# Gated cross-attention and mixture-of-experts block: router operands in three bf16 parts turned by DMA, and TensorE's attention and shared-expert loops written out

## The edit

- The rows of the second norm are split in three bf16 parts: ScalarE writes the first and the second, GpSimd subtracts each from the float32 rows. A transposing DMA turns all three (`xT2`) into a place of their own. TensorE's f32 transposes and ScalarE's copy of them are gone.
- The router weights are split in three bf16 parts once. One batch's router product is twelve bf16 matmuls of 24 columns (three parts of the rows times four feature tiles, against all three parts of the router) instead of four f32 products of 8 columns; VectorE adds the three groups of 8 columns in steps 7 and 0 of a group, where ScalarE copied 8 columns before.
- The splits run in steps 2 to 4 of a group instead of 4 and 5, the store and the DMA turn in steps 5 and 6.
- On TensorE the attention loop and the loop of the shared MLP are written out; the other engines keep theirs.
- The shared MLP's gate and up product of tile 22 stands before the last two down products of the experts.
- The turned load of the fourth group of tokens (`load_xs(3)`) is issued as four pieces in steps 6, 10, 14 and 18 of the experts, and the load into `y_sb` after them in step 20; every `load_xs` is four pieces.

```diff
...
         table_sb = words(4 * P)
-        router_sb = words(KT * E)
+        router_sb = words(KT * E).rearrange("p (t e) -> p t e", t=KT)
+        router_w = halves(words(KT * 3 * E // 2)).rearrange("p (t w e) -> p t w e", t=KT, w=3)
         gate_sb = words(2)
...
         xn2 = words(2 * D).rearrange("p (b n) -> p b n", b=2)
-        xT32 = words(2 * D).rearrange("p (b n) -> p b n", b=2)
-        xn2_rows = [halves(words(D)).rearrange("p (l n) -> p l n", l=2) for _ in range(2)]
+        xn2_rows = [halves(words(3 * D // 2)).rearrange("p (l n) -> p l n", l=3) for _ in range(2)]
+        xT2 = [halves(k_region[:, 4096 + i * 768:4096 + (i + 1) * 768]).rearrange("p (l t n) -> p l t n", l=3, t=KT)
+               for i in range(2)]
         stats = words(4 * 6).rearrange("p (c n) -> p c n", c=4)
...
         pr_mm, pr_hi, pr_lo = sem("pr_mm"), sem("pr_hi"), sem("pr_lo")
-        l2_mm, l2_up, xn2_lo = sem("l2_mm"), sem("l2_up"), sem("xn2_lo")
+        xn2_rest, xn2_mid, xn2_lo = sem("xn2_rest"), sem("xn2_mid"), sem("xn2_lo")
+        xT2_in, router_split = [sem("xT2_in0"), sem("xT2_in1")], sem("router_split")
         xn1_hi, xn1_lo = sem("xn1_hi"), sem("xn1_lo")
...
-        def run_experts(eng, step, first=0):
+        def run_experts(eng, step, first=0, last=NS + 3):
             for k in range(first, 6):
...
                     step(k, it)
-            for k in range(6 + 6 * TPX, NS + 3):
+            for k in range(6 + 6 * TPX, last):
                 step(k, None)
...
                             sp.dma_start(x1[:, b % 2, :], x[at(b, 4, it)]).then_inc(xres_in[b % 2], 16)
-                if m in (6, 7):
-                    b = 2 * (k // 8 - 1) + m - 6
+                if m in (5, 6):
+                    b = 2 * (k // 8 - 1) + m - 5
                     if within(b, NB):
...
                         sp.dma_start(xn2_b[at(b, 4, it)],
-                                     xn2_rows[b % 2].rearrange("p l n -> p (l n)")).then_inc(xn2_out[b % 2], 16)
+                                     xn2_rows[b % 2][:, 0:2, :].rearrange("p l n -> p (l n)"))\
+                            .then_inc(xn2_out[b % 2], 16)
+                        sp.dma_start_transpose(xT2[b % 2].rearrange("p l t n -> p (l t) n"),
+                                               xn2_rows[b % 2].rearrange("p l n -> p (l n)"))\
+                            .then_inc(xT2_in[b % 2], 16)
                 if -12 <= k < -8:
...
-            def load_xs(g, it):
-                sp.dma_start_transpose(xs[g % 2].rearrange("p l t n -> p (l t) n"), xn2_g[at(g, 2, it)])\
-                    .then_inc(xs_in[g % 2], 16)
+            def load_xs(g, it, parts=range(4)):
+                for i in parts:
+                    sp.dma_start_transpose(xs[g % 2].rearrange("p l t n -> p (l t) n")[:, :, i * S:(i + 1) * S],
+                                           xn2_g[at(g, 2, it), i * S:(i + 1) * S]).then_inc(xs_in[g % 2], 16)
             wo_h = Wo_t.rearrange("(h k) n -> h k n", h=H)
...
             sp.dma_start(gate_sb, gates).then_inc(const_in, 16)
-            sp.dma_start(router_sb.rearrange("p (t e) -> p t e", t=KT),
-                         router.rearrange("(t p) e -> p t e", t=KT)).then_inc(const_in, 16)
+            sp.dma_start(router_sb, router.rearrange("(t p) e -> p t e", t=KT)).then_inc(const_in, 16)
             for h in range(4):
...
                 sp.dma_start(y_d[4 + t], y_sb[:, t, :]).then_inc(y_out, 16)
-            for k in range(1, 4):
+            for k in range(1, 6 + 2 * TPX):
                 expert_step(k, None)
-            load_xs(3, None)
-            sp.wait_ge(y_out, 16 * 8)
-            sp.dma_start(y_sb, y_t[0]).then_inc(y_in, 16)
-            run_experts(sp, expert_step, 4)
+                if k in (6, 10, 14, 18):
+                    load_xs(3, None, [(k - 6) // 4])
+                if k == 20:
+                    sp.wait_ge(y_out, 16 * 8)
+                    sp.dma_start(y_sb, y_t[0]).then_inc(y_in, 16)
+            with sp.Fori(0, 2) as it:
+                for k in range(6 + 2 * TPX, 6 + 4 * TPX):
+                    expert_step(k, it)
+            for k in range(6 + 6 * TPX, NS + 3):
+                expert_step(k, None)
...
-            def misc_free(b, bl, it):
-
-                for s, c, top in ((l2_up, b, NB), (lg_up, bl, NB)):
-                    wait(pe, s, min(c, top) if it is None else c, 4, it)
-
             def misc(k, it):
...
                 c = k // 8
-                if m in (4, 5):
-                    b = 2 * (c - 1) + m - 4
-                    if within(b, NB):
-                        wait(pe, xn2_ready, b + 1, 4, it)
-                        misc_free(b, 2 * (c - 1), it)
-                        ln_transposes(xn2[:, b % 2, :], l2_mm)
                 if m in (6, 7):
...
                     if within(b, NB):
-                        wait(pe, l2_up, b + 1, 4, it)
-                        misc_free(2 * c, b, it)
-                        for t in range(KT):
-                            mm = pe.matmul(m_bank[:, 0:E], lhsT=xT32[:, b % 2, t * P:(t + 1) * P],
-                                           rhs=router_sb[:, t * E:(t + 1) * E], start=(t == 0), stop=(t == KT - 1))
+                        wait(pe, xT2_in[b % 2], 16 * (b // 2 + 1), 32, it)
+                        wait(pe, lg_up, b, 4, it)
+                        if b == 0:
+                            pe.wait_ge(router_split, 5)
+                        for n in range(3 * KT):
+                            mm = pe.matmul(m_bank[:, 0:3 * E], lhsT=xT2[b % 2][:, n // KT, n % KT, :],
+                                           rhs=router_w[:, n % KT].rearrange("p w e -> p (w e)"),
+                                           start=(n == 0), stop=(n == 3 * KT - 1))
                         mm.then_inc(lg_mm, 1)
-
-            def ln_transposes(rows, done):
-                for t in range(KT):
-                    mm = pe.transpose(m_bank[:, t * P:(t + 1) * P], rows[:, t * P:(t + 1) * P], ident_sb)
-                mm.then_inc(done, 1)
...
                 if m == 0:
-                    wait(pe, xs_in[g % 2], 16 * (g // 2 + 1), 16, it)
+                    wait(pe, xs_in[g % 2], 64 * (g // 2 + 1), 64, it)
                 if g == 0:
...
-            run_steps(pe, step, NU - 1)
+            for k in range(-12, NU):
+                step(k, None)
             gate_up(0, None)
...
-            run_experts(pe, expert_step)
+            run_experts(pe, expert_step, 0, NS)
+            pe.wait_ge(xmul, NS - 1)
+            gate_up(22, None)
+            for k in range(NS, NS + 2):
+                expert_step(k, None)
             pe.wait_ge(xmul, NS)
...
-            def shared_step(v, it):
+            def shared_step(v):
                 if v < 88:
-                    gate_up(v, it)
-                if v > 22:
-                    down(v - 1, it)
-
-            run_shared(pe, shared_step)
+                    gate_up(v, None)
+                down(v - 1, None)
+
+            for v in range(23, 89):
+                shared_step(v)
...
                         act.copy(xn1_rows[s][:, HI, :], x_ln[:, s, :]).then_inc(xn1_hi, 1)
-                if m in (4, 5):
-                    b = 2 * (c - 1) + m - 4
+                if m in (3, 4):
+                    b = 2 * (c - 1) + m - 3
+                    if within(b, NB):
+                        wait(act, xn2_rest, b + 1, 4, it)
+                        act.copy(xn2_rows[b % 2][:, 1, :], xn2[:, b % 2, :]).then_inc(xn2_mid, 1)
+                if m in (2, 3):
+                    b = 2 * (c - 1) + m - 2
                     if within(b, NB):
...
                         wait(act, xn2_out[b % 2], 16 * (b // 2), 32, it)
+                        wait(act, xT2_in[b % 2], 16 * (b // 2), 32, it)
                         act.copy(xn2_rows[b % 2][:, HI, :], xn2[:, b % 2, :]).then_inc(xn2_hi, 1)
-                        wait(act, l2_mm, b + 1, 4, it)
-                        act.copy(xT32[:, b % 2, :], m_bank[:, :]).then_inc(l2_up, 1)
-                if m in (6, 7):
-                    b = 2 * (c - 1) + m - 6
-                    if within(b, NB):
-                        wait(act, lg_mm, b + 1, 4, it)
-                        act.copy(logits[:, b, :] if it is None else logits[:, bass.ds(at(b, 4, it), 1), :],
-                                 m_bank[:, 0:E] if it is None else
-                                 m_bank[:, 0:E].rearrange("p (o e) -> p o e", o=1)).then_inc(lg_up, 1)
                 if it is None and within(k - FFN_FIRST, 12):
...
-            run_experts(act, expert_step)
+            run_experts(act, expert_step, 0, NS)
+            silu_step(22, None)
+            for k in range(NS, NS + 3):
+                expert_step(k, None)
             def shared_step(v, it):
-                if v < 88:
+                if 22 < v < 88:
                     silu_step(v, it)
...
                           cT[:, HI].rearrange("p h n -> p (h n)")).then_inc(ct_lo, 1)
+                if m in (7, 0):
```

(38 more changed lines are left out.)

## The program it belongs to

```python
x = x + tanh(g_xattn[0]) * cross_attention(layernorm(x), ctx_512, ...)
xn = layernorm(x).reshape(T, 512)                  # T = 4096: the second norm
logits = einsum('td,de->te', xn, router)           # E = 8, float32
topk_logits, sel = top_k(logits, 2)
cw = softmax(topk_logits)
# each expert takes at most 1280 tokens, in token order
gate, up = split(einsum('ecd,edm->ecm', buf, w_up_gate), [352])
routed = weighted scatter-add of einsum('eci,eid->ecd', silu(gate) * up, w_down)
shared = (silu(xn @ sh_gate) * (xn @ sh_up)) @ sh_down
x = x + tanh(g_ffn[0]) * (routed + shared)
```

## Baseline

| | us |
|---|---|
| median of 3 runs | 2077.86 |
| lowest, highest | 2076.29, 2079.13 |
| profiled execution's own time | 2085.08 |
| its span | 2083.2 |

### One profiled run, no edit

One profiled execution on the slowest core, in us unless ns is written; L12 is line 12 of the kernel. 1 busy time (PEld: TensorE's weight loads), 2 busy tenths in 40 slices (PEclk: granted clock), 3 DMA queues, 4 the chain that ended last, 5 costly groups with the idle time before them and its releaser, 6 DMA issues.

```text
span 2083.2 us, 33433 instructions
## 1 busy us (share of the span) xinstructions
PE 1989.5 (96%) x12484; PEld 1124.6 (54%) x12484; DVE 952.5 (46%) x1947; ACT 674.7 (32%) x1905; POOL 570.8 (27%) x651
## 2 busy tenths in 40 slices
PE   7799989999989999989998999999999999999999
PEld 7466656565656666544444555555554444444444
DVE  5666656565656666546632222222213334242333
ACT  5555545455545566522011222222210000000000
POOL 5533333333333354310022334333302110110101
PEclk9899999999999999999999999999999999999999
DMA  9212212222221232141328999999953721221202
GB/s 296 69 54 59 64 56 59 59 59 59 59 60 54 72 114 67 42 128 39 103 58 195 223 210 221 222 216 218 205 112 113 104 83 36 87 81 26 76 16 86
DMA packets 291380, 216.72 MB, mean 104 GB/s; under 512 B 224432, under 2 KB 230320, under 8 KB 291248
## 3 DMA queue, kind: packets, MB, share of 16 engines
q1 hardware_dynamic: 279728, 177.03, 33.1%
q0 software_dynamic: 11520, 37.76, 6.8%
HBM read 113.02 MB, written 48.23 MB: 77 GB/s over the span
## 4 chain that ended last, share of the span: by engine, by line
PE 85%; DVE 5%; DMA 3%; issue 3%; ACT 2%; POOL 2%; SPq 1%; DVEq 0%; POOLq 0%; ACTq 0%
PE o L568 15%; PE score L717 10%; PE p_bank L624 8%; PE o L801 8%; PE score L790 7%; PE m_bank L717 5%; PE p_bank L717 5%; PE o L728 5%; PE c_bank L581 4%; PE p_bank L790 3%; PE m_bank L790 3%; DVE arena L990 3%; PE t_bank L728 2%; PE c_bank L728 2%; PE score L602 2%
## 5 line engine op out<-in xcount | busy, mean ns | idle before, releaser
L568 PE MATMUL o<-arena 128*128 128x512 bf16 x1536 | 362.1, 386 | 37.7 <-issue 19.0
L568 PEld LDWEIGHTS o<-arena 128*128 128x128 bf16 x1536 | 147.5, 100 | 208.9 <-issue 37.1
L1353 POOL TENSOR_TENSOR arena<-arena 128x512 f32<-128x512 f32 x128 | 133.7, 1044 | 420.8 <-DVE arena L1006 419.1
L717 PE MATMUL score<-arena 128*128 128x512 bf16 x1056 | 237.0, 381 | 1.4 <-issue 0.7
L837 ACT ACTIVATE arena<-score,arena 128x128 f32<-128x128 f32 x512 | 181.4, 366 | 174.3 <-DVE arena L1030 174.3
L624 PE MATMUL p_bank<-arena 128*128 128x256 bf16 x1536 | 181.4, 275 | 0.0
L801 PE MATMUL o<-arena 128*128 128x512 bf16 (+1 forms) x720 | 171.4, 384 | 7.9 <-DMA arena<-arena 7.9
L717 PEld LDWEIGHTS score<-arena 128*128 128x128 bf16 x1056 | 103.6, 98 | 128.1 <-issue 4.1
L624 PEld LDWEIGHTS p_bank<-arena 128*128 128x128 bf16 x1536 | 146.7, 99 | 24.6 <-issue 0.8
L990 DVE TENSOR_TENSOR arena<-arena 128x512 bf16<-128x512 f32 (+2 forms) x219 | 150.5, 697 | 17.8 <-ACT arena L910 4.9
L790 PE MATMUL score<-arena 128*128 128x352 bf16 x960 | 152.0, 315 | 2.9 <-issue 2.9
(11 more groups left out here) (162 smaller groups left out, 2937.8 us busy)
## 6 DMA issues: line engine op xcount, KB each, us to landing
xrow_d<-arena SPq DMA_DIRECT2D x80, 256.0 KB, 3.3
arena<-w_expert SPq DMA_DIRECT2D x32, 544.0 KB, 4.9
arena<-w_shared SPq DMA_DIRECT2D x22, 384.0 KB, 3.6
arena<-x SPq DMA_DIRECT2D x16, 512.0 KB, 4.6
arena<-x SPq DMA_DIRECT2D x32, 256.0 KB, 2.8
x_d<-arena SPq DMA_DIRECT2D x32, 256.0 KB, 2.4
xn_d<-arena SPq DMA_DIRECT2D x32, 256.0 KB, 2.2
arena<-x_d SPq DMA_DIRECT2D x8, 1024.0 KB, 5.9
```

The costliest lines, as they stand in the source:

```text
L568: mm = pe.matmul(o_bank[b % 2][:, :], lhsT=cT[:, a, h, :], rhs=M_w[:, w, head_of(hg, h), :], start=(hg == 0 and n == 0), stop=(hg == 3 and ...
L717: mm = pe.matmul(dst[:, :], lhsT=wsh[m][:, a, col:col + P], rhs=xs[g % 2][:, w, t, :], start=(n == 0), stop=(n == 3 * KT - 1))
L1353: pool.tensor_tensor(prob[:, u % 4], prob[:, u % 4], rden[:, u % 4, :].unsqueeze(2).broadcast_to([P, 4, S]), ALU.mult).then_inc(normed, 1)
```

## On the chip

New time over old: 0.9838, so faster.

The changed kernel took 2045.07 us (median of 4 runs, 2043.80 to 2046.53) against 2078.49 us for the kernel before beside it: 33.4 us less, a ratio of 0.9838 with a 95% interval of 0.9821 to 0.9855. The traces are of one execution each. That of the kernel before took 2085.1 us, about 7 us over its median, so its stages may show more than the medians do.

What follows compares the result with a forecast made beforehand. TensorE was taken to bound the attention, VectorE's low parts close second in odd steps, and TensorE what follows. Minus 22, 4, 7, 3 and 8, plus 2, summed to minus 42: 2036 us, range 2018 to 2058.

Steps and rivals of the forecast that it cites:

- router term: Second norm and router in the attention: minus 7 for transposes, minus 3 for the product, plus 2 at the attention's end.
- the largest term: TensorE's written-out loops: 6.6 us for each of four attention jumps, counted as minus 22, and 4 more for the shared loop.
- 1 us a jump left for the other engines' own jumps: Attention loop: of 6.6 us a jump, 1 us stays because the other engines still jump, giving minus 22.
- the f32 transposes that leave TensorE: Router in the attention: 0.44 us a batch; half stand in odd steps and give little, so 16 times 0.44, minus 7.
- the shorter product: Router product on TensorE: 0.7 us a batch in bf16 against 0.81 in f32, minus 3 for 32 batches.
- the turns by DMA have a step to land, so I put nothing on them: Turned rows for the router product in the attention: the transposing DMAs were expected to cost nothing.
- the 2 us for the end of the attention: Where the attention ends: a longer chain there was put at plus 2 us.
- VectorE's added reduction: Steps 7 of the attention groups: it may take back the minus 3 of the bf16 router product.
- Twelve bf16 loads and matmuls: Router product on TensorE: 0.06 us each, somewhat over half of the f32 halves' 0.10, so 0.7 us a batch.
- The loads in pieces and the early tile: Experts' 7.9 us of DMA waits: pieces end most of 6.0, early tile 22 the other and its slow clock; minus 8.
- The shared loop: Shared MLP's loop on TensorE: writing out its one jump should give 4 us more.
- The slow case of the forecast: Transposing DMAs land late, TensorE waits over 2 us for each of 32 batches, other engines' jumps show: about 2095 us; slower 0.04.

## Afterwards

### Why the prediction was right in its total and wrong in its router term

**The main cause: TensorE's back jumps in the attention.** The forecast said that the written-out loop, not the router, was the largest term: 6.6 us a jump, four jumps, 1 us a jump left for the other engines' own jumps, so 22 us. That was right in kind and too small. With this loop alone written out, and on TensorE only, the kernel took 2048.2 us instead of 2078.2, and that is 30.0 of the 33.4 us that the whole change gave. In that kernel ten groups of eight steps with four jumps took 495.4 us instead of 525.2, and the waits on "issue" fell from 19.0 us to 0.2. One jump cost 7 to 8 us: a group of eight steps with a jump took 56.5 to 57.8 us, one without 49.6. The two waits of about 2.4 us and the slow matmuls are 6.6 of it. The 1 us a jump left for the other engines was too much: they still jump, and with TensorE's loop written out the groups with their jumps took 49.5 us like the others.

What the waits are can be read in part. Over the ten groups with the four jumps, the DMA queue of instruction loads shows 43 packets of 16 KB in the kernel before and 31 in the kernel with the attention loop alone written out, three fewer for each jump gone. At three of the four jumps one packet lies inside the second of the two waits. Over the whole span the profile's pages show 103 before and 89 after the full change:

```profile
q8 instruction: 103, 1.69, 0.4%
```
```profile
q8 instruction: 89, 1.46, 0.3%
```

The Trainium skill's page Advanced Engine Details and Errata, section ISA Cache, says that instructions are cached in lines of 16 KB, 256 instructions each; the trace agrees, with 1.69 MB in 103 packets. The same page of the Trainium skill, section Control Flow Timing, puts a branch at about 51 ns and a compare and branch at about 108 ns. What was measured around a jump of this loop is 7 to 8 us, so the branch itself is hardly any of it. That the rest is waiting for instruction loads fits the packets, but it is not shown. The length of the body does not settle it: the attention's body has about 785 matmuls and the shared MLP's 792, and that loop's jump cost 5.0, 1.5 and 0 us in three traces.

**The router: wrong, and of the other sign.** The forecast took 7 us for the f32 transposes that leave TensorE and 3 us for the shorter product, and added 2 us for a longer chain at the end: minus 8. Measured, the kernel before with every part of the change but the new router took 2038.7 us, 6.4 us less than the full change at 2045.1, so the new router costs about 6 us. The 95% intervals of the two just meet, but the stages of the two traces add up to the same 6.4 us. In a kernel that keeps the jumps the new router alone made no difference (2079.7 against 2078.2). The work on TensorE did shrink: a group without a late transfer took 48.8 us instead of 49.6, a gain of 0.8 where the forecast's 10 us over 16 groups make 0.6. The step that failed was "the turns by DMA have a step to land, so I put nothing on them", and with it the 2 us for the end of the attention, which measured 6.3. The slack was less than a step: the first turn of a group was issued about 4.2 us before the router product asked for it. What ate the gain and more, in the changed kernel's trace:

- In five of 32 batches, all in the ten groups, the router product waited for its turned rows, 5.2 us in all, up to 1.7 us each. The turn landed 3.7 to 6.1 us after its issue, 4.0 in the median. The first of the five, with the issue on SyncE's queue:

```profile
330.10 1.48 SPq L401 DMA_TRANSPOSE arena<-arena  x1
336.12 0.46 PE L660 MATMUL m_bank<-arena 128*128 128x24 bf16 x12 [1.73 <-DMA arena<-arena]
```

- Both router products of a group share one bank. The second waited 0.49 us in nearly every group until VectorE had read the first, 8.9 us in all over the attention. So the step in which it stands took 5.3 us instead of 5.1. The forecast had named VectorE's added reduction as a risk; what it costs is already inside the 48.8 us.
- Ten groups should so have gained 8 us and gained nothing: 495.4 us with the new router and 495.3 without. The late turns are 5.2 us of it. Behind the start of each of the five turns of the other engines' loop, one wait for VectorE is 0.6 us instead of 0.3, which makes 1.4; the last 1 us or so is not accounted for.
- In the rest of the attention, where GpSimd also splits the shared weights, its two added operations a group stand ahead of the probabilities: TensorE's waits for them grow to as much as 2.1 us from 1.3, and the stretch takes 188.9 us instead of 186.1 without the new router.
- Behind the attention the chain of splits (two copies on ScalarE, two subtractions of 1.15 us on GpSimd for each batch) stands in front of ScalarE's first activation of the shared MLP. The first wait there was 7.0 us, and 2.0 both before (first line) and without the new router. From the first shared product to the ranking product TensorE took 3.5 us longer than without the new router.

```profile
913.74 2.34 PE L728 MATMUL o<-arena 128*128 128x512 bf16 x6 [2.01 <-DVE arena L990]
```
```profile
889.45 2.72 PE L728 MATMUL o<-arena 128*128 128x512 bf16 x6 [7.00 <-DVE arena L995]
```

One size of it was wrong the other way. Twelve bf16 loads and matmuls were put at 0.7 us, estimated from the halves of the f32 product; they took 0.30 us, 25 ns each. The Trainium skill's page TensorE: Matmul & The Clock Gate, section Weight-path perf modes — Fast Weight Load (FWL) and DoubleRow, says that a faster weight load is on for 128 weights that are not FP32, measured there at about twice the speed. The trace has 25 ns for a bf16 load and matmul of 24 columns against 100 ns for an f32 half of 8, which is in that direction and further.

**The loads in pieces and the early tile: right in sign, too small.** Forecast minus 8 for both. With the loads whole and early again the kernel took 2052.0 us, so the pieces and their places are worth 6.9; with tile 22 late again it took 2049.7, so that is worth 4.7. The intervals of both overlap with the changed kernel's, the first only just, so neither size is sharp; in the traces the waits that they remove, 6.7 and 3.7 us, come back. The forecast did not see that the pieces also cost: the fourth load no longer blocks the experts (446.7 us before, 438.3 after), but with the second load in four pieces the way from the attention to the ranking product takes 48.8 us, and 44.6 with whole loads.

**The shared loop: 4 us forecast, nothing measured.** Its one jump showed waits of 2.6 and 0.4 us in the profiled execution of the kernel before, and with the slow matmuls behind them it cost 5.0 us there. That execution was about 7 us slower than the median. Written out alone, it gave 1.2 us, with an interval from 4.6 us less to 0.6 us more. With only the attention loop written out, the same jump, still a loop, showed no wait and no instruction load near it, and the shared stage was as short as in the changed kernel, 501.5 us. One trace of one execution had been read as a fixed cost.

So the total of minus 42 against minus 33.4 comes from errors that partly cancel: the loops and the experts gave about 9 us more than forecast, and the router was off by 14 us the other way. That the total came as near as 9 us is in part luck. The separately measured parts, 30.0, 1.2, 6.9 and 4.7 less and 6.4 more, add up to 36 us less, 3 us from what all of them did together.

The slow case of the forecast does not come out of its own terms: 32 waits of 2 us are 64 us, which over 2036 makes 2100 before any jump is counted, and not 2095. The measured waits for turned rows were five, 5.2 us in all.

### What to carry to other kernels

In a kernel bound by TensorE, look at the "issue" waits in front of the first instruction of a loop's body and at the pace of the matmuls behind them; here one back jump of the attention's loop cost 7 to 8 us, and writing out one engine's loop took that away while the others kept theirs. Work taken from the bounding engine is worth what the new path's waits leave of it: ask for every moved piece when its transfer lands, who reads its bank before it can be used again, and what it stands in front of where the stage ends. A cost seen at one place in one profile should be seen in a second profile before it goes into a sum.

### What the runs showed of the hardware

- A back jump of the attention's body of 16 steps on TensorE cost 7 to 8 us: in the trace of the kernel before, two waits of 2.0 to 2.6 us, and behind them some 4 us of matmuls at a granted clock of 0.50 to 0.56. The jump of the shared MLP's loop, whose body has as many matmuls, cost 5.0, 1.5 and 0 us in the traces of three programs.
- Bf16 weight loads of 128x128 with matmuls of 24 columns followed each other every 25 ns (twelve in 0.30 us); f32 ones of 8 columns took 0.10 us a half.
- One transposing transfer of 512 rows of 1,024 bf16 values on the queue of the experts' small turned transfers held TensorE up by 6.0, 6.7 and 7.5 us in three traces; in four pieces spread over 12 steps the longest such wait was 0.5 us.
